# The four shared down products from split operands

**Trace summary.** How to read it: one execution, slowest core, us unless ns; L and a number is a source line. 1 busy time by engine, 2 the same in 40 slices (tenths; PEclk the granted TensorE clock), 3 DMA queues, 4 the chain that set the end, 5 groups by cost and what they waited for, 6 DMA issues and landing times.

```text
span 277.8 us, 3345 instructions
## 1 busy us (share of the span) xinstructions
PE 262.2 (94%) x918; PEld 159.6 (57%) x918; DVE 187.9 (68%) x439; ACT 153.0 (55%) x236; POOL 86.6 (31%) x66
## 2 busy tenths in 40 slices
PE   8947769999999999999999999999999999999992
PEld 7643546656565665656565655656566656665650
DVE  4789998648783879557974878467964846483422
ACT  2674966437933686447833795357744754444401
POOL 2252707301634124610742144510760106002000
PEclk9986989999999999999999999999999999999998
DMA  6940000000001000010001000000001000100101
GB/s 188 314 157 0 4 0 0 1 0 2 1 0 47 0 2 0 2 47 0 0 0 47 0 0 0 17 31 0 2 0 47 0 0 4 47 0 0 47 2 38
DMA packets 5085, 7.29 MB, mean 26 GB/s; under 512 B 1920, under 2 KB 2816, under 8 KB 4944
## 3 DMA queue, kind: packets, MB, share of 16 engines
q1 hardware_dynamic: 4784, 7.08, 8.1%
q10 hardware_dynamic: 288, 0.05, 0.1%
HBM read 5.03 MB, written 2.10 MB: 26 GB/s over the span
## 4 chain that ended last, share of the span: by engine, by line
PE 83%; DVE 8%; ACT 5%; issue 2%; POOL 1%; ACTq 0%; DVEq 0%; POOLq 0%
PE bank L866 20%; PE bank L756 10%; PE bank L758 10%; PE bank L757 10%; PE bank L862 9%; PE bank L856 6%; PE bank L770 6%; PE bank L836 3%; PE bank L826 3%; PE bank L833 3%; PE bank L907 2%; DVE scaled_cum L485 2%; PE bank L785 1%; PE bank L815 1%; DVE log_cum L476 1%
## 5 line engine op out<-in xcount | busy, mean ns | idle before, releaser
L756 PE MATMUL bank<-x_hi,w_hi 128*128 128x512 f32 x128 | 69.7, 545 | 1.4 <-ACT cand L284 1.2
L866 PE MATMUL bank<-h_gated,down 128*128 128x512 f32 x128 | 63.1, 596 | 0.0
L330 ACT ACTIVATE gelu<-bank 128x512 f32<-128x512 f32 x64 | 36.9, 598 | 47.2 <-PE bank L758 44.1
L601 DVE TENSOR_TENSOR h_gated<-gelu,bank 128x512 f32<-128x512 f32 x64 | 43.5, 681 | 24.9 <-PE bank L856 21.2
L758 PE MATMUL bank<-x_lo,w_hi 128*128 128x512 f32 x128 | 51.0, 399 | 0.0
L757 PE MATMUL bank<-x_hi,w_lo 128*128 128x512 f32 x128 | 50.9, 398 | 0.0
L756 PEld LDWEIGHTS bank<-x_hi,w_hi 128*128 128x128 f32 x128 | 24.4, 191 | 16.4 <-issue 10.6
L862 PE MATMUL bank<-h_shared,down 128*128 128x512 f32 x64 | 31.9, 604 | 1.9 <-DVE h_shared L592 1.9
L757 PEld LDWEIGHTS bank<-x_hi,w_lo 128*128 128x128 f32 x128 | 24.4, 191 | 14.1 <-issue 10.8
L393 POOL TENSOR_TENSOR scaled<-scaling,new_info 128x512 f32<-128x512 f32 x8 | 11.3, 1406 | 65.1 <-ACT scaling L298 65.1
L866 PEld LDWEIGHTS bank<-h_gated,down 128*128 128x128 f32 x128 | 23.7, 189 | 13.3 <-issue 10.0
(11 more groups left out here) (109 smaller groups left out, 381.5 us busy)
## 6 DMA issues: line engine op xcount, KB each, us to landing
out_T<-out_sb SPq DMA_DIRECT2D x8, 256.0 KB, 2.1
x_all<-in_xT SPq DMA_DIRECT2D x1, 1280.0 KB, 10.2
x_all<-in_xT SPq DMA_DIRECT2D x3, 256.0 KB, 5.0
w_raw<-in_r1T SPq DMA_DIRECT2D x1, 512.0 KB, 6.0
down<-in_r2T SPq DMA_DIRECT2D x1, 512.0 KB, 8.2
w_raw<-in_s1T SPq DMA_DIRECT2D x1, 256.0 KB, 5.0
w_raw<-in_s3T SPq DMA_DIRECT2D x1, 256.0 KB, 5.9
down<-in_s2T SPq DMA_DIRECT2D x1, 256.0 KB, 6.4
```

The source lines that it names most:

```text
L330: nc.scalar.activation(gelu[e % 3][:], bank[e % 3][:], ACT.Gelu).then_inc(gelu_ready, 1)
L601: nc.vector.tensor_tensor(h_gated[e % 4][:], gelu[e % 3][:], GATE[e % 2][:], ALU.mult)\
L756: nc.tensor.matmul(out, w_hi[:, w - W1, :], hi, start=start, stop=False)
L866: nc.tensor.matmul(ACC[:], down[:, SU + e, :], h_gated[e % 4][:], start=False, stop=(e == E - 1))\
```

**Old kernel.**

- Time, median of 3: 280.25 us (280.06 to 280.52)
- Profiled execution: time, span: 279.6 us, 277.8 us
- PE busy: 262.2 us, 94%
- DVE busy: 187.9 us, 68%
- ACT busy: 153.0 us, 55%
- POOL busy: 86.6 us, 31%
- Chain that ended last: PE 83%, DVE 8%, ACT 5%, issue 2%, POOL 1%

**Task.**

```python
def _L1_cond_ref(x, t_emb, W_router, router_bias, s_w1, s_w3, s_w2, r_w1, r_w2):
    for e in range(N_SHARED):                                   # 2
        h = silu(x_flat @ s_w1[e].T) * (x_flat @ s_w3[e].T)     # 256 wide
        shared_out = shared_out + h @ s_w2[e].T
    shared_out = shared_out / N_SHARED
    s = sigmoid(router_in @ W_router.T)
    ...                                                         # top 2 of 8, normalized: gates_full
    for e in range(N_EXPERTS):                                  # 8
        h = gelu(x_flat @ r_w1[e].T, approximate=False)         # 128 wide
        routed_out = routed_out + h @ r_w2[e].T * gates_full[:, e:e + 1]
    out = (shared_out + routed_out) / (N_SHARED + TOP_K)
x = x + _L0_cond_ref(...)   # gated recurrence: sigmoids, logs, two cumulative sums
x = x + _L1_cond_ref(...)
x = x + _L2_cond_ref(...)   # linear and low-rank product, gelu
x = x + _L3_cond_ref(...)   # mask
```

**Change tried.** The shared part of `down` is split once, ahead of the first step, into `down_hi` (ScalarE) and `down_lo` (GpSimd). In each step ScalarE copies each of the four `h_shared` to `h_hi`, and GpSimd subtracts it from `h_shared` into `h_lo`; each shared down product becomes three float32r matmuls. TensorE's order changes: the shared products 0 to 3 move behind the gate spreadings 0, 1, 2 and 3.

```diff
+        down_hi = sb("down_hi", [128, SU, 128], F32R)
+        down_lo = sb("down_lo", [128, SU, 128], F32R)
+        h_hi = sb("h_hi", [128, SU, N], F32R)
+        h_lo = sb("h_lo", [128, SU, N], F32R)
...
# ScalarE, shared(g)
                     nc.scalar.activation(silu[s % 2][:], PAIRS[s][0][:], ACT.Silu).then_inc(silu_ready, 1)
+                    if s >= 2:
+                        h_high(g, s - 2)
+                h_high(g, 2)
+                h_high(g, 3)
+
+            def h_high(g, s):
+                act.wait_ge(h_shared_ready, g.count(SU, s + 1))
+                nc.scalar.activation(h_hi[:, s, :], h_shared[:, s, :], ACT.Copy).then_inc(h_hi_ready, 1)
...
# ScalarE, ahead of the first step
             logs(Step(1), Step(-1))
+            act.wait_ge(down_loaded, 32)
+            nc.scalar.activation(down_hi[:], down[:, 0:SU, :], ACT.Copy).then_inc(down_split, 1)
             step(Step(0))
...
# GpSimd
+            def h_low(g, s):
+                pool.wait_ge(h_hi_ready, g.count(SU, s + 1))
+                nc.gpsimd.tensor_tensor(h_lo[:, s, :], h_shared[:, s, :], h_hi[:, s, :].bitcast(F32),
+                                        ALU.subtract).then_inc(h_lo_ready, 1)
...
                 if after_next.runs:
                     gate_total(after_next)
+                for s in range(SU):
+                    h_low(g, s)
                 if nxt.runs:
                     scale(nxt)
...
             new_infos(Step(1))
+            pool.wait_ge(down_split, 1)
+            nc.gpsimd.tensor_tensor(down_lo[:], down[:, 0:SU, :], down_hi[:].bitcast(F32),
+                                    ALU.subtract).then_inc(down_split, 1)
             step(Step(0))
...
# TensorE
             def shared_down(g, s):
                 if g.first and s == 0:
                     pe.wait_ge(down_loaded, 32)
+                    pe.wait_ge(down_split, 2)
                 pe.wait_ge(h_shared_ready, g.count(SU, max(s + 1, 2)))
-                nc.tensor.matmul(ACC[:], down[:, s, :], h_shared[:, s, :], start=(s == 0), stop=False)
+                pe.wait_ge(h_lo_ready, g.count(SU, s + 1))
+                nc.tensor.matmul(ACC[:], down_hi[:, s, :], h_hi[:, s, :], start=(s == 0), stop=False)
+                nc.tensor.matmul(ACC[:], down_lo[:, s, :], h_hi[:, s, :], start=False, stop=False)
+                nc.tensor.matmul(ACC[:], down_hi[:, s, :], h_lo[:, s, :], start=False, stop=False)
...
                     low_rank(prev)
-                shared_down(g, 0)
-                if not g.plus(2).runs:
-                    shared_down(g, 1)
                 transpose_gates(g)
                 up(g, 0)
                 up(g, 1)
-                if g.plus(2).runs:
-                    shared_down(g, 1)
                 up(g, 2)
                 spread_gate(g, 0)
+                shared_down(g, 0)
                 if not g.first:
                     linear(prev)
                 spread_gate(g, 1)
-                shared_down(g, 2)
-                shared_down(g, 3)
+                shared_down(g, 1)
                 for e in range(E):
                     if e + 3 < E:
                         up(g, e + 3)
                     if e + 2 < E:
                         spread_gate(g, e + 2)
+                    if e < 2:
+                        shared_down(g, e + 2)
                     if e == E - 2 and g.plus(1).runs:
                         route(g.plus(1))
```

More of the change, by code:

```diff
@@ L175, in build @@
         shared_split, routed_split = sem("shared_split"), sem("routed_split")
+        down_split, h_hi_ready, h_lo_ready = sem("down_split"), sem("h_hi_ready"), sem("h_lo_ready")
         consts_ready = sem("consts_ready")
```

**Estimate beforehand.** TensorE was taken to bound the steady steps; ScalarE's delay was to outweigh its gain: +10.8 us over six steps, -1.4 us in the last two, sum +9.4 us, so 289.6 us, range 282.5 to 293.5 us.

**Effect.** Change in run time: +10.0%.

The changed kernel takes 308.26 us (307.58 to 308.96) beside 280.24 us: ratio 1.0999, 95% interval 1.0970 to 1.1028. The span of the profiled execution grows from 277.8 to 307.1 us.

A forecast was written before the change was run, and what follows sets the result against it.

The forecast's parts named there:

- ScalarE's delay: ScalarE, steady step: the last two roundings push the log chain about 1.6 us back; +1.8 us a step, +10.8 over six.
- the step that failed: GpSimd: four subtractions, about 1.3 us each, end before the scaled product needs it; may slow VectorE somewhat, no price given.
- The last two steps: Last two of eight steps: no log chain, so each saves about 0.7 us, -1.4 us together.
- The first step: Counted among the six steps that prepare the gates of a later one, each +1.8 us.
- TensorE's gain: TensorE, shared down products: three rounded products take 0.70 us instead of 0.86; 0.84 us a step, at most 6.7 over eight.
- a slack of only 0.5 us: TensorE's fourth gate spreading: slack of 0.5 us after the second gated product; the spreading would start 1.1 us later.
- the gain kept whole: Strongest way to the other side: unseen slack takes up ScalarE's delay, about 274.5 us; chance of faster 0.13.

**Why the prediction was wrong: the direction held, a second cost as large as the first was missed.**

**The main cause.** The change costs 28.0 us (280.24 to 308.26). Kernels with its parts taken out give the sum: the split products alone, in the old order and with h set to zero, took 278.21 us (-1.9); with TensorE's new order (the shared products behind the products that spread the gates over the partitions) 283.64 us (+5.4); with ScalarE's roundings added 295.39 us (+11.8), with GpSimd's subtractions added instead 295.88 us (+12.2); with both, the changed kernel, 308.26 us (+24.6, close to the sum of the two). So the loss is two costs of about 12 us each, and 5.4 us for the new order. ScalarE's rounding stands ahead of the log chain (the logarithms and exponentials of the recurrence, and VectorE's sums of them), and GpSimd's subtraction holds VectorE, the gate chain above all (the small operations that pick the experts and make their gates). In what follows the steady steps are those between the first of the eight and the last two. The gain that should have paid for them was never over 2 us.

**ScalarE's delay: right in the steady step, too small for the whole kernel.** The prediction said that the last two roundings, which wait for the third and fourth h_shared, push the logarithms back by 1.6 us, the fourth gate spreading (TensorE's product that spreads one expert's gate over the partitions) by 1.1 us and a steady step out by 1.8 us. With the roundings and without the subtractions, log_cum came 1.54 us later in its step, the fourth gate spreading 1.15 us later, and the step took 32.52 us instead of 30.56, +1.96. Moving the two roundings behind the logarithms gave back 8.5 of 11.8 us. But the kernel without subtractions took 295.39 us, where 289.6 was forecast for the whole change: the first step lost more than a steady one, and the last two gained nothing (both below).

**GpSimd's subtractions: the step that failed.** The prediction asked whether the four subtractions end before GpSimd's own next work needs them, found that they do, said that "beside VectorE's work they may slow it somewhat", and gave that no price: in its sum they stand at nothing. They cost 12.2 us alone and 12.9 us beside the roundings, and what they cost is paid on VectorE. An operation of VectorE that reads two operands from SBUF and meets a subtraction does not end before it does: in the last step 1.27 us instead of 0.18, in a steady step 1.15 instead of 0.19. So it went with a tensor_scalar of one operand (1.03 us instead of 0.14, in the last step) and, with the roundings left out, with a cast of one operand (1.29 instead of 0.18). The operations that read one operand from PSUM, h_shared above all, kept their 0.64 us beside the same subtractions. Without the subtractions no operation of the gate chain was held in those places, and VectorE's busy time was 188.2 us with 439 instructions; with them, 198.8 us with the same 439.

This is as the Trainium skill has it in SBUF — State Buffer, Who interferes with whom: an instruction of VectorE with two SBUF inputs contends with a GpSimd instruction that reads SBUF, and the loser is blocked fully. The trace agrees for the 1.27 and 1.15 us. The Trainium skill counts tensor_scalar, in the same section, among those that can enter a two-port mode and so contend. The trace agrees for the one of 0.14 us that took 1.03. The trace of the kernel before showed a hold too: in a steady step one small operation of the gate chain took 0.97 us where its neighbours took 0.19, beside GpSimd's gate sum, and ended as that ended.

```profile
123.79 1.29 POOL L412 TENSOR_TENSOR gate_sum<-forget,inp 128x512 f32<-128x512 f32 x1 [6.79 <-ACT inp L280]
```

```profile
124.16 0.97 DVE L542 TENSOR_TENSOR one<-ranked,first 128x32 f32<-128x32 f32 x1
```

**The last two steps: forecast as a gain of 0.7 us each, measured as losses of 3.56 and 4.84 us.** They prepare no later gates of the recurrence and have no log chain, so ScalarE's roundings do cost nothing there (28.08 us with the roundings alone, 28.07 with neither, in the seventh). But two subtractions fall into the gate chain, TensorE waits 2.5 us for the gates, and behind that wait in the last step its granted clock is half for about 5 us (matmuls 0.43 us apart instead of 0.23). With the subtractions left out, or only started behind the gate chain, the seventh step took 28.1 us instead of 31.5. The gain of 0.7 us was lost to the new order: with h set to zero the seventh step took 27.34 us in the old order and 28.07 in the new, where it had been 27.97.

**The first step: forecast as one more steady step, +1.8 us, measured as +6.7 up to the second step.** From the last gate products ahead of it to the second step's start, 38.15 us became 45.40. With neither roundings nor subtractions it was 39.63 us, with the subtractions alone 41.79, with the roundings alone 43.34, and 40.56 with the last two of these roundings behind the logarithms. So the roundings cost 3.7 us here, against 1.55 in a steady step, and the subtractions 2.2. Two operations of the gate chain were held (1.25 and 1.18 us), and TensorE waited 5.86 us for the gates; with neither it still waited 3.80 us, since the first shared product no longer stands ahead of the transposes of the gates. Later in the step, in the changed kernel, TensorE waits 1.88 us for a gelu and 0.65 us for a gated product (an expert's hidden values times its gates), and its granted clock is 0.50 from 52.3 to 55.3 us. The kernel with the roundings alone has these waits and such a stretch too; the kernel before has full clock there. Eight matmuls 0.43 us apart instead of 0.23 are about 1.5 us, an estimate from these rows.

**TensorE's gain: the price of a product was right, what it is worth was not.** Three float32r products do take 0.70 us instead of 0.86. But the prediction itself had found a slack of only 0.5 us at the fourth gate spreading, where TensorE is bound by VectorE, and still gave about 274.5 us as the time with the gain kept whole (by its own 6.7 us that is 273.5). With h set to zero and in the old order a steady step gained 0.28 us of the forecast 0.84, as its fourth gate spreading waited for a gated product from VectorE and came only 0.38 us earlier; the last two steps, without a log chain, gained 0.63 and 0.64, and the whole kernel 1.9 us. The new order puts shared products behind spreadings that wait for VectorE, and so turns work that filled a wait into work behind it: +5.4 us, of which the prediction counted one product of 0.70 us a step.

**What stays open.** Starting the subtractions later did not help the steady step (33.43 us beside 33.42), because the last one then held forget_norm, an operation of the log chain, for 1.04 us, and the low-rank product waited 1.77 us for its input z. Whether a place exists where they hold nothing was not tried, nor was a kernel that joins the late roundings, the late subtractions and the old order.

**What to carry to other kernels.**

Work given to an idle engine has to be priced by whom it holds as well as by when it must be done: list VectorE's operations in the window of each new GpSimd pass, and count the rest of the pass for each of them that reads two SBUF operands, and for a tensor_scalar or cast between SBUF tiles, which were held here too. A chain of small dependent operations was the dearest neighbour here: starting the same passes behind it took 8.1 us off the kernel. On the engine that rounds, place the rounding behind the chain that sets the step, not where its input happens to come ready. And a product that fills another engine's wait is worth more where it stands than its own saving: before moving one, see which wait the next instruction has.

**What the runs showed of the hardware that was not expected.**

A hold is nearly all or nothing: 0.14 us became 1.03 beside one subtraction, while h_shared, with one operand in PSUM, kept its mean (682 ns over 32, 684 in the kernel before) and its 0.64 us beside the subtractions. Moved in time, the hold in a steady step stayed as long (about 1 us), and only its victim changed. A wait of TensorE of 2.48 us was followed by about 5 us at a granted clock of 0.50, while with the subtractions left out the wait there was 0.52 us and the clock behind it 1.00; so a late gate chain was paid twice.
